# A 256-channel state-space scan: four states of 64 channels per unit instead of one state of 256

**Profiler page.** How to read it: one execution, slowest core, us unless ns; L and a number is a source line. 1 busy time by engine, 2 the same in 40 slices (tenths; PEclk the granted TensorE clock), 3 DMA queues, 4 the chain that set the end, 5 groups by cost and what they waited for, 6 DMA issues and landing times.

```text
span 19477.4 us, 209814 instructions
## 1 busy us (share of the span) xinstructions
PE 16801.6 (86%) x52352; PEld 7112.0 (37%) x52352; DVE 16553.7 (85%) x15366; ACT 11631.1 (60%) x18543; POOL 12745.5 (65%) x5892
## 2 busy tenths in 40 slices
PE   8899989999899998999899998999989998777766
PEld 5333333333333333333333333333333333222222
DVE  0799989999899998999899998999989998899964
ACT  1566656666566665666566665666656665666631
POOL 0577767777677776777677776777767776777730
PEclk8899989999899998999899998999989998899975
DMA  3100010000100001000100001000010001000025
GB/s 116 40 32 32 32 30 31 32 32 32 30 32 32 32 32 30 32 32 33 32 31 32 32 32 30 32 32 32 31 31 32 32 32 26 5 5 5 5 99 198
DMA packets 368334, 717.96 MB, mean 37 GB/s; under 512 B 82829, under 2 KB 83827, under 8 KB 350596
## 3 DMA queue, kind: packets, MB, share of 16 engines
q1 hardware_dynamic: 358852, 647.88, 10.1%
q10 hardware_dynamic: 9216, 67.11, 0.8%
HBM read 562.82 MB, written 152.12 MB: 37 GB/s over the span
## 4 chain that ended last, share of the span: by engine, by line
PE 57%; DVE 16%; issue 15%; DMA 4%; ACT 4%; POOL 4%; DVEq 1%; SPq 0%; POOLq 0%; ACTq 0%
PE banks L441 25%; PE banks L354 11%; DVE banks L910 9%; PE banks L419 4%; DVE h_mem L918 4%; PE banks L427 4%; PE banks L432 3%; POOL weighted L1048 3%; DMA windows_mem<-g_scr 3%; PE banks L448 2%; PE banks L376 2%; PE banks L349 1%; DVE yt L927 1%; PE banks L367 1%; PE banks L365 1%
## 5 line engine op out<-in xcount | busy, mean ns | idle before, releaser
L1048 POOL TENSOR_TENSOR weighted<-h_mem,c_sb 128x1024 f32<-128x1024 f32 x4096 | 9688.9, 2369 | 5013.5 <-PE banks L441 3937.9
L918 DVE TENSOR_TENSOR_SCAN h_mem<-decay_mem,h_mem,banks 128x512 f32<-128x512 f32 x8192 | 10042.1, 1268 | 145.6
L441 PE MATMUL banks<-weighted,ident 128*128 128x512 f32 x16384 | 8201.5, 624 | 203.8 <-DVE yt L927 156.6
L910 DVE TENSOR_TENSOR banks<-u,banks 128x1024 f32<-128x1024 f32 x4096 | 4979.5, 1216 | 1026.7 <-PE banks L427 977.7
L670 ACT ACTIVATE decay_mem<-dt,A 128x512 f32<-128x512 f32 x8192 | 5403.1, 714 | 58.2 <-POOL dt L1072 58.2
L677 ACT ACTIVATE c_sb<-banks 128x512 f32<-128x512 f32 x4096 | 2445.6, 597 | 4492.7 <-PE banks L432 4482.2
L441 PEld LDWEIGHTS banks<-weighted,ident 128*128 128x128 f32 x16384 | 3245.3, 200 | 3105.0 <-issue 2225.0
L427 PE MATMUL banks<-parts,onehot 96*128 96x512 bf16 x4096 | 1648.6, 403 | 1040.2 <-DVE h_mem L918 1006.7
L354 PE MATMUL banks<-windows_mem,w_taps 128*32 128x512 f32 (+3 forms) x12288 | 2314.8, 577 | 0.0
L432 PE MATMUL banks<-parts,onehot 96*128 96x512 bf16 x4096 | 1631.5, 398 | 17.7 <-ACT c_sb L677 17.7
L427 PEld LDWEIGHTS banks<-parts,onehot 96*128 96x128 bf16 x4096 | 462.6, 113 | 3186.3 <-DVE h_mem L918 2183.1
(11 more groups left out here) (121 smaller groups left out, 13023.4 us busy)
## 6 DMA issues: line engine op xcount, KB each, us to landing
windows_mem<-in_x SPq DMA_DIRECT2D x256, 1792.0 KB, 7.1
xr_scr<-xr SPq DMA_DIRECT2D x256, 256.0 KB, 2.0
h_mem<-xr_scr SPq DMA_DIRECT2D x64, 1024.0 KB
out<-h_mem ACTq DMA_DIRECT2D x64, 1024.0 KB, 9.3
g_in<-g_tok SPq DMA_DIRECT2D x256, 59.5 KB, 2.6
g_tok<-q_feat SPq DMA_DIRECT2D x8, 1088.0 KB
g_scr<-g SPq DMA_DIRECT2D x256, 34.0 KB
decay_mem<-g_scr SPq DMA_DIRECT2D x32, 136.0 KB
```

Of the source, the lines that this page charges most:

```text
L441: last = nc.tensor.matmul(y_ps[h], ident[:, :], weighted[:, n % WRING, h, :], start=n == 0, stop=n == S - 1)
L910: nc.vector.tensor_tensor(unit_ps[n % 2], u[:, par, :, :], b_ps[n % 2][:, None, :].broadcast_to([128, HALVES, CH]), ALU.mult) \
L918: nc.vector.tensor_tensor_scan(h[:, n, half, :], decay[:, n % DRING, half, :], unit_ps[n % 2][:, half, :], h[:, n, half, CH - 1:CH], ALU.m ...
L1048: nc.gpsimd.tensor_tensor(weighted[:, n % WRING, :, :], h[:, n, :, :], c_sb[:, n % CRING, None, :].broadcast_to([128, HALVES, CH]), ALU.mu ...
```

**Old kernel.**

| what | value |
|---|---|
| median of 3 runs | 19479.38 us (19466.84 to 19487.06) |
| profiled execution | 19479.18 us, span 19477.4 us |
| PE busy | 16801.6 us (86%), mean granted clock 0.91 |
| DVE busy | 16553.7 us (85%) |
| POOL busy | 12745.5 us (65%) |
| ACT busy | 11631.1 us (60%) |
| PE sums, L441 | 16384 matmuls, 8201.5 us |
| ACT copies of C, L677 | 4096, 2445.6 us |
| ACT decays, L670 | 8192, 5403.1 us |
| POOL weigh, L1048 | 4096, 2369 ns each |
| DMA of a window, 1792 KB | 7.1 us from issue to landing |
| 1600 to 3000 us: PE, DVE, POOL busy | 1226.37, 1234.95, 960.50 of 1400 us; clock 0.93 |
| 17200 to 18600 us (no layer 0 beside the scan): the same | 1055.57, 1276.75, 1020.75 of 1400 us; clock 0.92 |

**Reference program.**

```python
xm, z = split(xf @ in_proj_w.T)
xm = silu(causal_conv4(xm) + conv_b)
dtr, Bm, Cm = split(xm @ x_proj_w.T, [8, 8 + 16])
dt = softplus(dtr @ dt_proj_w.T + dt_proj_b)
A = -exp(A_log)                                   # [256, 16]
def step(h, t):                                   # h: [256, 16]
    h = exp(dt[t][:, None] * A) * h + dt[t][:, None] * Bm[t] * xm[t][:, None]
    return h, h @ Cm[t]
y = (scan(step) + D * xm) * silu(z)
out = leaky_relu(batch_norm(y @ out_proj_w.T)) + xf
```

**Patch.** A unit is now four states of 64 channels: partition 4c + k holds channel pair c at state k of the group, so that a unit is still 128 x 1024. There are four groups of four units. B and C are spread once per group (eight fp32 matmuls per chunk in place of 32 bf16 ones), and the three bf16 parts are gone, with the copies and subtractions that made them. dt and u are stored to DRAM and read back with every row repeated on four partitions (four stores and four reads each, per chunk). The four states are summed by matmuls with a 128 x 32 matrix, four of them for each two units, each into its own 32 partitions of the bank. VectorE's maximum of the softplus becomes a Relu on ScalarE. `unit_ps` is one pair of banks instead of two overlapping ones, so a `mix` waits for both scans before it. The states sit in a ring of four units instead of sixteen, and a scan waits for the `weigh` of four units before. The front end uses two PSUM banks, and its steps move to other slots.

```diff
--- before.py
+++ after.py
-CRING = 4
-WRING = 2
+WRING = 4
+GS = 4
+GROUPS = S // GS
+PAIRS = DI // 64
+HCOLS = 2 * CH + GROUPS - 2
...
+        h_mem = sb("h_mem", [128, WRING * 2 * HCOLS])
+        h_ring = h_mem[:, :].rearrange("c (k i t) -> c k i t", k=WRING, i=2)
+        decay_mem = sb("decay_mem", [128, DRING * 2 * CH])
+        decay = decay_mem[:, :].rearrange("c (k i t) -> c k i t", k=DRING, i=2)
+        weighted = sb("weighted", [128, WRING, 2, CH])
+        spread_mem = sb("spread_mem", [128, 2 * PAIRS * 2 * CH])
+        spread = spread_mem[:, :].rearrange("c (a p i t) -> c a p i t", a=2, p=PAIRS, i=2)
+        dt4, u4 = spread[:, 0, :, :, :], spread[:, 1, :, :, :]
+        def states(par, n):
+            first = GROUPS - 1 - n // PAIRS + (CH - 1 if par else 0)
+            return h_ring[:, n % WRING, :, first:first + CH]
...
-        b_ps = [banks[:, 0, :], banks[:, 2, :]]
-        unit_ps = [banks[:, 1::-1, :], banks[:, 1:3, :]]
-        c_ps = banks[:, 3, :]
+        unit_ps = banks[:, 0:2, :]
+        bc_ps = [banks[:, 2, :], banks[:, 3, :]]
         y_ps = [banks[:, 4, :], banks[:, 5, :]]
         fe = banks[:, 6, :]
-        xz_ps = [fe, c_ps]
+        ke = banks[:, 7, :]
+        z_ps = [ke, fe]
+        dt_ps = [fe, ke]
+        x_ps = [fe, banks[:, 3, :]]
...
+            def store_rates(scr, rates, stored):
+                for k in range(2):
+                    for i in range(2):
+                        at = scr[64 * k + i:64 * k + i + 1, :]
+                        first = 64 * k + 32 * i
+                        sync.dma_start(bass.AP(at.tensor, at.offset, [[2 * CH, 32], [128 * CH, HALVES], [1, CH]]),
+                                       rates[first:first + 32, :, :]).then_inc(stored, 16)
+            def store_dt(f):
+                sync.wait_ge(s["dt_ready"], after(f))
+                store_rates(dt_scr, dt, dt_stored)
+                sync.wait_ge(dt_stored, f * 64 + 80)
+                sync.sem_inc(dt_kept, 1)
+            def store_u(f):
+                sync.wait_ge(s["u_ready"], after(f))
+                store_rates(u_scr, u, u_stored)
+                sync.wait_ge(u_stored, f * 64 + 80)
+                sync.sem_inc(u_kept, 1)
+            def pair_rows(scr, p):
+                at = scr[64 * p:64 * p + 1, :]
+                return bass.AP(at.tensor, at.offset, [[2 * CH, 32], [0, GS], [1, 2 * CH]])
+            def spread_dt(f, p):
+                sync.wait_ge(s["decay_ready"], after(f * S - PAIRS + p))
+                sync.dma_start(dt4[:, p, :, :].rearrange("c i t -> c (i t)"), pair_rows(dt_scr, p)).then_inc(dt_spread[p], 16)
+            def spread_u(f, p):
+                sync.wait_ge(s["mixed"], after(f * S - PAIRS + p))
+                sync.dma_start(u4[:, p, :, :].rearrange("c i t -> c (i t)"), pair_rows(u_scr, p)).then_inc(u_spread[p], 16)
...
                         store_xr(q - 1)
+                    if ahead:
+                        store_dt(f)
+                        spread_dt(f, 0)
+                        store_u(f)
+                        spread_dt(f, 1)
+                        spread_dt(f, 2)
+                        spread_u(f, 0)
+                        spread_dt(f, 3)
+                        spread_u(f, 1)
                     if layer0 and not last:
                         window(img + 1, local + 2, j, q + IMG_CH + 2)
+                    if ahead:
+                        spread_u(f, 2)
+                        spread_u(f, 3)
...
+            def spread_b(q, g, par):
+                if g == 0:
+                    pe.wait_ge(s["dbl_ready"], after(q))
+                pe.wait_ge(s["mixed"], after((q * GROUPS + g) * PAIRS - PAIRS - 1))
+                pe.wait_ge(s["c_ready"], after(q * GROUPS + g))
+                nc.tensor.matmul(bc_ps[g % 2], onehot[:, g, :], dbl[0:BC, par, :],
                                  start=True, stop=True).then_inc(s["b_done"], 1)
...
-            def sum_unit(q, n):
-                pe.wait_ge(s["multiplied"], after(q * S + n))
-                if n == 0:
+            def sum_units(q, m):
+                g, h = m // 2, m % 2
+                pe.wait_ge(s["multiplied"], after(q * S + 2 * m + 1))
+                if m == 0:
                     pe.wait_ge(s["y_taken"], after(q * 2 - 1))
-                for h in range(HALVES):
-                    last = nc.tensor.matmul(y_ps[h], ident[:, :], weighted[:, n % WRING, h, :],
-                                            start=n == 0, stop=n == S - 1)
+                for k in range(2):
+                    for i in range(2):
+                        first = 64 * k + 32 * i
+                        last = nc.tensor.matmul(y_ps[h][first:first + 32, :], pick[:, :],
+                                                weighted[:, (2 * m + k) % WRING, i, :], start=g == 0,
+                                                stop=g == GROUPS - 1)
...
-                        if n < S - 1:
-                            spread_b(q, n + 1, par)
-                            spread_c(q, n + 1, par)
-                        elif ahead:
-                            spread_b(f, 0, 1 - par)
-                            spread_c(f, 0, 1 - par)
-                        if n >= 2:
-                            sum_unit(q, n - 2)
-                        elif prev:
-                            sum_unit(q - 1, S - 2 + n)
-                        if n == 0 and ahead:
+                        if n % 2 == 1 and n >= 3:
+                            sum_units(q, (n - 3) // 2)
+                        if n == 1 and prev:
+                            sum_units(q - 1, 7)
+                        g = n // 4 + 1
+                        if n % 4 == 0:
+                            if g < GROUPS:
+                                spread_c(q, g, par)
+                            elif ahead:
+                                spread_c(f, 0, 1 - par)
+                        if n % 4 == 2 and g > 1:
+                            if g < GROUPS:
+                                spread_b(q, g, par)
+                            elif ahead:
+                                spread_b(f, 0, 1 - par)
...
+                        if n == 1:
                             if ahead:
                                 pe.wait_ge(s["g_copied"], after(f))
                                 project_x(f, 1 - par, 0)
+                                pe.wait_ge(s["c_ready"], after(q * GROUPS + 1))
                                 project_x(f, 1 - par, 1)
+                            if layer0:
+                                pe.wait_ge(s["s_taken"], after(c - 1))
+                            project_z(q, par, 0)
+                        if n == 2:
+                            if ahead:
                                 pe.wait_ge(s["x_ready"], after(f * 2))
-                            else:
-                                if layer0:
-                                    pe.wait_ge(s["relu_done"], after(c - 1))
-                                if prev:
-                                    pe.wait_ge(s["xr_ready"], after(q - 2))
-                            project_z(q, par, 0)
+                            project_z(q, par, 1)
                             if ahead:
                                 pe.wait_ge(s["x_ready"], after(f * 2 + 1))
-                            project_z(q, par, 1)
+                            spread_b(q, 1, par)
+                            pe.wait_ge(s["z_ready"], after(q * 2))
+                            if ahead:
+                                project_dbl(f, 1 - par)
+                        if n == 4 and ahead:
                             pe.wait_ge(s["z_ready"], after(q * 2 + 1))
-                        if n == 4 and ahead:
-                            project_dbl(f, 1 - par)
-                        if n == 6 and ahead:
-                            project_dt(f, 0)
-                            project_dt(f, 1)
-                        if n == 7 and prev:
+                            project_dt(f, 1 - par, 0)
+                            project_dt(f, 1 - par, 1)
...
+            def softplus_positive(f):
+                act.wait_ge(s["sp_sum"], after(f))
+                nc.scalar.activation(sp_c[:, :, :], sp_c[:, :, :], ACT.Relu).then_inc(s["sp_pos"], 1)
+            def decays(q, n):
+                g, p = n // PAIRS, n % PAIRS
+                if g == 0:
+                    act.wait_ge(dt_spread[p], q * 16 + 32)
                 act.wait_ge(s["scanned"], after((q * S + n) * 2 - (2 * DRING - 1)))
-                for h in range(HALVES):
-                    last = nc.scalar.activation(decay[:, n % DRING, h, :], dt[:, par, h, :], ACT.Exp,
-                                                scale=A[:, h, n:n + 1])
+                for i in range(2):
+                    last = nc.scalar.activation(decay[:, n % DRING, i, :], dt4[:, p, i, :], ACT.Exp,
+                                                scale=A[:, g, 2 * p + i:2 * p + i + 1])
...
+            def take_c(q, g):
```

(150 more changed lines are left out.)

187 lines of the change are left out of this document (85 added, 102 removed).

**Predicted.** VectorE was taken as the bound: 9.6 us lost less 3.1 us new per chunk gives 6.5 us, 1660 us over 256 chunks; with 120 us for image starts, 19480 - 1660 + 120, about 17950 us, range 17600 to 18650 us.

**Effect.** New time over old: 0.9435, so faster.

The kernel after takes 18379.47 us (median of four runs, 18376.71 to 18380.23) against 19480.49 us: a ratio of 0.9435, 95% interval 0.9423 to 0.9446. That is 1101 us less. The forecast was 17950 us, so the time is 430 us above it and inside the range.

A forecast was written before the change was run, and what follows sets the result against it.

The forecast's parts named there:

- The bound: VectorE bounds the kernel wherever it scans; TensorE, about as busy, matters only through the waits it gives VectorE.
- The forecast's 9.6 us: VectorE's expected loss per chunk: 3.0 us of softplus maximum and two subtractions, and 6.6 us of waits ahead of them.
- the longer slot: On VectorE, a mix now waits for both scans: 0.12 us lost per unit, 1.9 us per chunk.
- The waits to lose: VectorE's waits ahead of the softplus maximum, subtractions and mixes: 184.2 us over 28 chunks, 6.6 us per chunk, would go.
- the serial round through DRAM: At each image start, a new serial trip through DRAM costs some 15 us, 120 us in all.
- the allowance for new waits: 1.2 us per chunk for new waits on the repeated dt and u and on sums before the gate.
- Why B was late: Most VectorE waits come from TensorE being late with B; its load falls, sums from 8201.5 us to about a third.
- The lower clock as a danger: Less loaded TensorE gets its low clock, is late again; 10 us more per chunk gives 20500 us; chance of slower 0.10.

**Why the prediction was right, and where its sum was off.**

- **Main cause.** The kernel fell from 19480 to 18379 us because VectorE, which sets the pace inside an image, lost three operations and nearly all of its waits inside a chunk. A chunk with layer 0 beside it fell from 69.2 to 64.9 us (means of 217 chunks, as are the parts that follow). It lost 2.9 us of work (the maximum of the softplus and two subtractions of the bf16 parts), 3.9 us of waits for B, 1.4 us for the parts and 0.3 us for the sums; against that stand 1.2 us more for the slots and 3.1 us of a new wait on the keys. Taking the three operations out of the kernel before, and nothing else, gave 575 us, and VectorE then waited 1326 us for B instead of 978. The other half of the gain comes from B being on time. That this is because B is ready a group of four units ahead is found by exclusion, since the grouping alone was not run: putting the sums' old TensorE cost back into the new kernel (18579 us) brought back 7.7 us of waits for B, and putting its dt products back on one bank (18843 us) none. Both at once, and the new places of the front end's other steps, were not tried.
- **The bound, right.** The forecast took VectorE as the bound, with 3.0 us of work and 6.6 us of waits to lose per chunk. With the new wait on the keys taken away, by moving the key additions one slot later, a chunk with layer 0 took 61.8 us, 7.4 us less than before. The forecast's 9.6 us, less 1.9 us for the longer slot, give 7.7. That they agree so well is partly luck, as the next two points show: 8.5 us were lost and 1.2 us came for the slot.
- **The longer slot: right for a slot, too large for a chunk.** A mix that waits for both scans was estimated at 0.12 us more for each of 16 slots, 1.9 us per chunk. A bare slot went from 3.62 to 3.75 us. A slot with another VectorE operation between its scan and the next mix hardly grew (with the batch statistics 4.22 us in both kernels), so the chunk lost 1.2 us.
- **The waits to lose: too large by the image start.** The 6.6 us were an average over 28 chunks, one of them across an image start, and 40 of the 184 us counted stood at that start, on the parts, the softplus and u. They did not go away: over the eight starts the kernel before waits some 334 us there, and the kernel after 463 us on the repeated u. The sum counted the 334 us as gained. For the serial round through DRAM it added 15 us a start, an estimate with no row behind it; the wait grew by 16 us, and the interval across a boundary by 10.8 us (133.6 to 144.4).
- **The step that failed: the allowance for new waits.** It was 1.2 us per chunk, on the repeated dt and u and on the sums. Those waits are nearly absent inside an image: all eight waits on the repeated u stand at image starts, and the wait for the sums fell from 70.8 to 4.3 us. Instead VectorE stood in front of the first of two small additions for the keys of layer 0, which the change puts in slot 6 while its input x_t stands behind the softplus in ScalarE's queue: 895.6 us over the run, 218 of them in the first stretch, where the kernel before has 247, so 3.1 us in each of 217 chunks. Moving these additions by one slot gave 664 us (17715 us). The kernel lies 430 us above the forecast. The waits of the image starts (334 us) and the keys beyond the allowance (some 370 us) are more than that, and the slots that grew less and the sums' waits that went make up for most of the rest.
- **Why B was late, wrong.** The forecast put it down to TensorE's load and expected relief from cheaper sums. With 15 of 32 sum matmuls per chunk left out, the kernel before took 20024 us, 546 us more, and VectorE waited longer for B (1221 us over the run instead of 978). In the kernel before TensorE stands idle for 1.6 and 1.4 us between steps of the front end while the matmul of B is behind them in its queue. With fewer sums its granted clock fell from 0.91 to 0.79 and the dt products' instructions went from 910 to 1109 ns. That this made the kernel slower is likely but not shown apart: in the last image the clock fell as well, from 0.92 to 0.70, and the chunk stayed at 68.7 us. In the kernel after, the cheaper sums, with the lower clock that comes with them, are worth about 200 us. The expected gain came all the same, because B no longer follows the front end by one slot.
- **The lower clock as a danger.** It came (0.71 of full speed over the run against 0.91), and no cost of it shows. Zero-weight matmuls that held it at 0.91 made the kernel 200 us slower, and apart from the wait for the sums that they brought, the chunk with layer 0 stayed at 65 us.
- The Trainium skill, TensorE: Matmul & The Clock Gate, section "Part 1: The HAM clock gate", says that "the default state is throttled, and activity releases the throttle". The traces agree: 0.91 with all sums, 0.79 with 15 fewer per chunk.

**What to carry to other kernels.**

A slow neighbour that makes the pacing engine wait may be standing in its own queue, not short of time: look at what its instruction stood behind before making its work cheaper, and expect that its granted clock may fall once it has less to do. Here an operand made ready a group of units ahead stayed on time both with the neighbour's old load and with its old front end put back. An average of waits over a stretch can hold waits that happen once per image: take them out before multiplying by the number of chunks. When steps are moved between slots, check for each small instruction on the pacing engine that its input comes out of the other queue in time; a 0.2 us addition cost 3 us here, and one slot gave them back.

**What the runs showed of the hardware that was not expected.**

- With 15 of 32 sum matmuls per chunk left out the kernel before became slower: 19478 to 20024 us, with a dt product's instructions at 1109 ns each instead of 910 in the same stretch.
- The softplus maximum (two inputs in SBUF) took 1.20 us with GpSimd idle beside it, and 2.46 us in a run where GpSimd was multiplying; the two GpSimd instructions beside it then took 5.72 us, where two took 4.69 us elsewhere in the kernel before. From the timelines of the kernel before and of the one with 15 of 32 sum matmuls left out:

```profile
6056.36 1.20 DVE L901 SCALAR_TENSOR_TENSOR sp_c<-sp_e,sp_c 128x1024 f32<-128x1024 f32 x1
```

```profile
6025.92 5.72 POOL L1049 TENSOR_TENSOR weighted<-h_mem,c_sb 128x1024 f32<-128x1024 f32 x2
...
6026.94 2.46 DVE L902 SCALAR_TENSOR_TENSOR sp_c<-sp_e,sp_c 128x1024 f32<-128x1024 f32 x1
```

The Trainium skill, SBUF — State Buffer, section "SBUF: two separate sides", says that a VectorE instruction with two SBUF inputs and a GpSimd instruction that reads SBUF use a shared port pair under an exclusive lock: whichever starts first has it for the whole instruction. These rows agree: 2.46 us is about 1.20 us and the time until the first multiply ended. The mix, with B in PSUM, kept its 1.2 us throughout.
- GpSimd's product of the states and C went from 2369 to 2184 ns per unit at the same shape. No run tells why.
